# Two selective scans: rows two steps ahead, the running y summed by TensorE, two du x B products per step on GpSimd

## The edit

GpSimd makes the products of items 5 and 14 in place of 3, 5 and 7. The step size is projected at item 5 and du is made at item 10. The rows of a step are fetched two steps ahead. u and y move in four pieces of positions; y is stored during items 6 to 9 of the next tile's first step, and u is loaded during the last step. TensorE adds the running y to psY as a seventeenth term, and ScalarE copies the sum back at item 5 of the next step. The running y is started at item 15. The diff:

```diff
--- before.py
+++ after.py
@@ -346,15 +346,18 @@
     LATE = 1
     T = 3 * groups
 
-    ON_POOL = (3, 5, 7)
+    ON_POOL = (5, 14)
     NP = len(ON_POOL)
     ND = N - NP
     AHEAD, FORE = 2, 2
 
-    PROJECT, ABS, EXP, RELU, ADD1, SUB1, LN = 7, 8, 8, 8, 9, 9, 10
-    REST, LOG, DT, DU = 9, 10, 11, 12
-    PARAMS, TAKE, BEGIN_Y = 5, 3, 10
+    PROJECT, ABS, EXP, RELU, ADD1, SUB1, LN = 5, 6, 6, 6, 7, 7, 8
+    REST, LOG, DT, DU = 7, 8, 9, 10
+    PARAMS, TAKE, BEGIN_Y = 2, 5, 15
+    PIECES = 4
+    STORE_Y, FETCH = 6, 14
     per_load = 32
+    per_tile = 32 * PIECES
     per_row = 16 * shared
     SPAN = 128 // shared
     RP = C // r_rows if r_rows else 0
@@ -480,9 +483,16 @@
                 sp.dma_start(parm[:], par[j]).then_inc(params_loaded, 16)
                 sp.dma_start(wd[:], wdt[j]).then_inc(params_loaded, 16)
 
-            def load_u(g, j):
+            def piece(m):
+                return slice(m * L // PIECES, (m + 1) * L // PIECES)
+
+            def load_u(g, j, m):
                 for n, (s, z) in enumerate(((0, 64), (64, 128))):
-                    sp.dma_start(u[s:z, :], u_of(g, j, n)).then_inc(u_loaded, 16)
+                    sp.dma_start(u[s:z, piece(m)], u_of(g, j, n)[:, piece(m)]).then_inc(u_loaded, 16)
+
+            def store_y(g, j, m):
+                for n, (s, z) in ((1, (64, 128)), (0, (0, 64))):
+                    sp.dma_start(y_of(g, j, n)[:, piece(m)], yacc[s:z, piece(m)]).then_inc(y_stored, 16)
 
             def load_c(g, i):
 
@@ -501,7 +511,7 @@
                     sp.dma_start(brow[q * SPAN:(q + 1) * SPAN, m % RB, :],
                                  bc_in[g, k, o:o + 1, c * C:(c + 1) * C].to_broadcast([SPAN, C])).then_inc(brow_loaded[m % RB], 16)
 
-            def tile(g, j, nxt):
+            def tile(g, j, nxt, before):
 
                 t = g * 3 + j
                 for i in range(I):
@@ -518,31 +528,43 @@
                             load_brow(g, m + RB)
                         elif nxt:
                             load_brow(nxt[0], m + RB - S * NP)
-                    if n == 0:
-
-                        if s < S - 1:
-                            sp.wait_ge(b_spread, START + (t * S + s) * ND)
-                            load_step(g, s + 1)
-                        elif nxt:
-                            sp.wait_ge(b_spread, START + (t * S + s) * ND)
-                            load_params(nxt[1])
-                            load_step(nxt[0], 0)
-                            load_u(*nxt)
-                sp.wait_ge(y_added, START + t * S + S)
-                for n, (s, z) in ((1, (64, 128)), (0, (0, 64))):
-                    sp.dma_start(y_of(g, j, n), yacc[s:z, :]).then_inc(y_stored, 16)
+                    if n == FETCH and (s + 2 < S or nxt):
+
+                        sp.wait_ge(b_spread, START + (t * S + s + 1) * ND)
+                        if s + 2 < S:
+                            load_step(g, s + 2)
+                        else:
+                            if s + 2 == S:
+                                load_params(nxt[1])
+                            load_step(nxt[0], s + 2 - S)
+                    if before and s == 0 and STORE_Y <= n < STORE_Y + PIECES:
+
+                        sp.wait_ge(y_added, START + t * S)
+                        store_y(*before, n - STORE_Y)
+                    if nxt and s == S - 1 and n % 2 == 0 and n < 2 * PIECES:
+
+                        sp.wait_ge(du_made, START + t * S + S)
+                        sp.wait_ge(y_started, START + t + 1)
+                        load_u(*nxt, n // 2)
 
             load_params(0)
             load_step(0, 0)
-            load_u(0, 0)
+            for m in range(PIECES):
+                load_u(0, 0, m)
             for i in range(CB):
                 load_c(0, i)
             for m in range(RB):
                 load_brow(0, m)
+            load_step(0, 1)
+            before = None
             for g in range(groups):
                 for j in range(3):
-                    tile(g, j, (g, j + 1) if j < 2 else (g + 1, 0) if g + 1 < groups else None)
-            sp.wait_ge(y_stored, START + 32 * T)
+                    tile(g, j, (g, j + 1) if j < 2 else (g + 1, 0) if g + 1 < groups else None, before)
+                    before = (g, j)
+            sp.wait_ge(y_added, START + T * S)
+            for m in range(PIECES):
+                store_y(*before, m)
+            sp.wait_ge(y_stored, START + per_tile * T)
 
         @block.tensor
         def _(pe):
@@ -581,8 +603,17 @@
 
                     pe.wait_ge(y_added, START + t * S + s)
                 pe.wait_ge(p_made, START + t * I + i + 1)
+                if n == N - 1 and s == 0:
+                    pe.wait_ge(y_started, START + t + 1)
                 for x, y in BANKS:
-                    mm = nc.tensor.matmul(psY[:, x:y], ident[:], p[:, n % PB, x:y], start=(n == 0), stop=(n == N - 1))
+                    mm = nc.tensor.matmul(psY[:, x:y], ident[:], p[:, n % PB, x:y], start=(n == 0), stop=False)
+                if n == N - 1:
+
+                    k, c = s // halves, s % halves
+                    v = chunk(yacc[:], k, c)
+                    for x, y in BANKS:
+                        mm = nc.tensor.matmul(psY[:, x:y], ident[:],
+                                              v[:, x // height:y // height, :] if k % 2 else v[:, x:y], start=False, stop=True)
                 mm.then_inc(y_summed, 1)
 
             def ahead_of(t, i, last=False):
@@ -657,11 +688,16 @@
                     act.wait_ge(wm_made, START + i + 1)
                     nc.scalar.activation(w[:], w[:], ACT.Ln).then_inc(ln_made, 1)
 
+            def take_y(t, s):
+                act.wait_ge(y_summed, START + t * I + (s + 1) * N)
+                k, c = s // halves, s % halves
+                nc.scalar.activation(chunk(yacc[:], k, c), as_chunk(psY[:, 0:C], k), ACT.Copy).then_inc(y_added, 1)
+
             def exp_a(t):
                 act.wait_ge(a_bounded, START + t + 1)
                 nc.scalar.activation(A_next[:], A_next[:], ACT.Exp).then_inc(a_exp, 1)
 
-            def tile(t, last):
+            def tile(t, last, first=False):
 
                 act.wait_ge(a_exp, START + t + 1)
                 act.wait_ge(a_made, START + t * I)
@@ -676,15 +712,19 @@
                     act.wait_ge(h_made, START + t * I + i - AB + 1)
                     nc.scalar.activation(a[i % AB][:, 0:C], dt[:, s % 2, :], ACT.Exp,
                                          scale=A[:, s // halves, n:n + 1]).then_inc(a_made, 1)
+                    if n == TAKE and s:
+                        take_y(t, s - 1)
+                    elif n == TAKE and not first:
+                        take_y(t - 1, S - 1)
                     if nxt:
                         if n == PROJECT:
                             project(*nxt)
                         softplus(*nxt, n)
                     if i == BEGIN_Y:
 
-                        act.wait_ge(y_stored, START + 32 * t)
+                        act.wait_ge(y_stored, START + per_tile * t)
                         act.wait_ge(y_added, START + t * S)
-                        act.wait_ge(u_loaded, START + 32 * (t + 1))
+                        act.wait_ge(u_loaded, START + per_tile * (t + 1))
                         nc.scalar.activation(yacc[:], u[:], ACT.Copy, scale=dsum[:]).then_inc(y_started, 1)
                     if s == S - 1 and n == 12 and not last:
                         exp_a(t + 1)
@@ -693,9 +733,11 @@
             project(0, 0)
             for n in range(ABS, LN + 1):
                 softplus(0, 0, n)
-            with act.Fori(0, T - 1) as t:
+            tile(0, False, first=True)
+            with act.Fori(1, T - 1) as t:
                 tile(t, False)
             tile(T - 1, True)
+            take_y(T - 1, S - 1)
 
         @block.gpsimd
         def _(pool):
@@ -720,7 +762,7 @@
                     pool.wait_ge(dt_made, START + i + 1)
                     pool.wait_ge(b_made, START + (i - 1) * ND)
                     if s == 0:
-                        pool.wait_ge(u_loaded, START + 32 * (t + 1))
+                        pool.wait_ge(u_loaded, START + per_tile * (t + 1))
                     k, c = s // halves, s % halves
                     nc.gpsimd.tensor_tensor(as_chunk(du[:, s % 2, :], k), as_chunk(dt[:, s % 2, :], k),
                                             chunk(u[:], k, c), ALU.mult).then_inc(du_made, 1)
@@ -788,17 +830,7 @@
                 nc.vector.tensor_tensor_scan(h[:, n, :], a[i % AB][:, 0:C], b[:, i % BB, :],
                                              0.0 if s % halves == 0 else h[:, n, C - 1:C], ALU.mult, ALU.add).then_inc(h_made, 1)
 
-            def add_y(t, s):
-                dve.wait_ge(y_summed, START + t * I + (s + 1) * N)
-                k, c = s // halves, s % halves
-                if s == 0:
-                    dve.wait_ge(y_started, START + t + 1)
-                else:
-                    dve.wait_ge(y_added, START + t * S + s)
```

(17 more changed lines are left out.)

## The computation

```python
delta = softplus(delta + bias)
def step(h, inp):
    ut, dt, Bt, Ct = inp
    h = exp(dt[..., None] * A) * h + (dt * ut)[..., None] * Bt[:, :, None, :]
    return h, einsum('bkdn,bkn->bkd', h, Ct)
...
y = ys + D * u          # then the four directions are summed
```

## Baseline

| what | value |
|---|---|
| time of the profiled execution | 16385.79 us |
| its span | 16384.0 us |
| TensorE busy, mean granted clock | 11270.1 us (69%), 0.838 |
| VectorE busy | 12070.9 us (74%) |
| ScalarE busy | 6971.5 us (43%) |
| GpSimd busy | 10855.1 us (66%) |
| VectorE y addition, l0s, l1s | 1773 ns x96, 1133 ns x144 |
| VectorE du x B, l0s, l1s | 1198 ns, 864 ns |
| VectorE scan that takes a carry, l0s, l1s | 2340 ns, 1673 ns |
| GpSimd state x C, l0s, l1s | 2353 ns, 1676 ns |

### Its profile

One profiled execution on the slowest core, in us unless ns is written; L12 is line 12 of the kernel. 1 busy time (PEld: TensorE's weight loads), 2 busy tenths in 40 slices (PEclk: granted clock), 3 DMA queues, 4 the chain that ended last, 5 costly groups with the idle time before them and its releaser, 6 DMA issues. The chain is left out here.

```text
span 16384.0 us, 152571 instructions
## 1 busy us (share of the span) xinstructions
PE 11270.1 (69%) x35656; PEld 5616.6 (34%) x35656; DVE 12070.9 (74%) x11212; ACT 6971.5 (43%) x8797; POOL 10855.1 (66%) x5782
## 2 busy tenths in 40 slices
PE   6547767676767777666677777777777776757566
PEld 3322222222222222243333333333333333546345
DVE  2349989898989889644788888888888888242355
ACT  5544444444444444424444444444444444312144
POOL 0029999998989999200799999898998998003200
PEclk7779899898989989767898889888888989857756
DMA  3347777777777777532555555555555555243411
GB/s 100 100 113 178 181 180 180 183 180 181 181 180 180 180 183 180 145 97 70 152 176 173 174 169 174 174 173 172 171 172 170 174 174 187 73 128 107 94 48 51
DMA packets 1034624, 2482.60 MB, mean 152 GB/s; under 512 B 286945, under 2 KB 385513, under 8 KB 1011761
## 3 DMA queue, kind: packets, MB, share of 16 engines
q1 hardware_dynamic: 1033777, 2473.43, 54.9%
HBM read 2234.19 MB, written 238.73 MB: 151 GB/s over the span
## 5 line engine op out<-in xcount | busy, mean ns | idle before, releaser
L746 POOL TENSOR_TENSOR l1s_p<-l1s_h,l1s_c 128x704 f32<-128x704 f32 x2304 | 3829.4, 1676 | 504.0 <-DVE l1s_h L788 308.8
L746 POOL TENSOR_TENSOR l0s_p<-l0s_h,l0s_c 128x1024 f32<-128x1024 f32 x1536 | 3592.8, 2353 | 362.0 <-DVE l0s_h L788 207.8
L585 PE MATMUL l1s_psY<-l1s_p,l1s_ident 128*128 128x512 f32 (+1 forms) x9216 | 3569.5, 521 | 307.1 <-DVE l1s_yacc L799 293.8
L585 PE MATMUL l0s_psY<-l0s_p,l0s_ident 128*128 128x512 f32 x6144 | 3219.2, 656 | 310.0 <-DVE l0s_yacc L799 309.1
L677 ACT ACTIVATE l1s_a<-l1s_dt,l1s_A 128x704 f32<-128x704 f32 x2304 | 1959.6, 851 | 2968.0 <-DVE l1s_h L788 2960.8
L677 ACT ACTIVATE l0s_a<-l0s_dt,l0s_A 128x1024 f32<-128x1024 f32 x1536 | 1716.1, 1118 | 2949.2 <-DVE l0s_h L788 2924.7
L788 DVE TENSOR_TENSOR_SCAN l0s_h<-l0s_a,l0s_h,l0s_b 128x1024 f32<-128x1024 f32 x1152 | 2684.3, 2340 | 23.4 <-POOL l0s_b L734 23.4
L788 DVE TENSOR_TENSOR_SCAN l1s_h<-l1s_a,l1s_h,l1s_b 128x704 f32<-128x704 f32 x1536 | 2554.6, 1673 | 8.3 <-POOL l1s_b L734 8.3
L585 PEld LDWEIGHTS l1s_psY<-l1s_p,l1s_ident 128*128 128x128 f32 x9216 | 1779.1, 213 | 1921.9 <-issue 1377.7
L776 DVE TENSOR_TENSOR l1s_b<-l1s_du,l1s_psB 128x704 f32<-128x704 f32 x1872 | 1618.2, 864 | 742.4 <-PE l1s_psB L575 473.2
L776 DVE TENSOR_TENSOR l0s_b<-l0s_du,l0s_psB 128x1024 f32<-128x1024 f32 x1248 | 1495.1, 1198 | 529.6 <-PE l0s_psB L575 295.3
(11 more groups left out here) (308 smaller groups left out, 14268.9 us busy)
## 6 DMA issues: line engine op xcount, KB each, us to landing
l1s_c<-bc SPq DMA_DIRECT2D x2304, 352.0 KB, 3.7
l0s_c<-bc SPq DMA_DIRECT2D x3072, 256.0 KB, 4.3
l1s_brow<-bc SPq DMA_DIRECT2D x432, 352.0 KB, 4.6
l0s_brow<-bc SPq DMA_DIRECT2D x576, 256.0 KB, 5.2
signs<-l0a_sg SPq DMA_DIRECT2D x32, 768.0 KB, 9.7
l0b_S<-signs SPq DMA_DIRECT2D x16, 1536.0 KB, 12.3
a<-l2b_A SPq DMA_DIRECT2D x16, 1536.0 KB, 5.1
l2c_A<-a SPq DMA_DIRECT2D x32, 768.0 KB, 11.3
```

The lines of the kernel that those rows point to most:

```text
L585: mm = nc.tensor.matmul(psY[:, x:y], ident[:], p[:, n % PB, x:y], start=(n == 0), stop=(n == N - 1))
L746: nc.gpsimd.tensor_tensor(p[:, n % PB, :], h[:, n, :], c_[:, i % CB, :], ALU.mult).then_inc(p_made, 1)
```

## Timing with the edit

The kernel now needs 3.1% more time.

The changed kernel takes 16887.08 us (16872.54 to 16902.84, 4 runs) against 16373.22 us in the runs of before beside it: 1.0313 times the time, 95% interval 1.03 to 1.0326. It is slower by 514 us.

What follows compares the result with a forecast made beforehand. The prediction took VectorE to pace both scans, with idle time mainly from waits for du and B. Its terms, 510 - 295, gave about +200 us; taking somewhat less, it forecast 16530 us, between 16080 and 16820 us.

Steps and rivals of the forecast that it cites:

- VectorE sets the pace of both scans: Both scans: 16 scans, 13 du x B products and one y addition per step leave VectorE little idle time.
- The wait for du goes, and a longer one for the product of state 14 replaces it: GpSimd's item 14 product behind the step-size chain: waits 3.3 us in l0s, 2.3 us in l1s per step; +220 us.
- The stops at tile boundaries go: Tile boundaries, 6 and 12 tiles: early row fetches and spread stores remove most of an estimated 200 us.
- VectorE trades the y addition for a product: VectorE in each step: y addition (1.77 and 1.13 us) replaced by a product (1.20 and 0.86 us), saving about 95 us.
- The wait behind the projection grows: VectorE's 2.62 us wait for B becomes about 4.5 us in l0s, about 0.5 us longer in l1s: +290 us.
- Somewhat less than the sum, as the clock may stay high: Whole kernel: somewhat less than the summed +200 us was taken, since the clock may stay high.
- The strongest way to a faster kernel: GpSimd reaches item 14 in time: 503 us of du waits and 200 us at boundaries go, about 15700 us.
- The four terms: Whole kernel: item 14 wait +220, B waits +290, boundaries 200 saved, y trade 95 saved; about +200 us.

## Afterwards

### Why the prediction was right in its direction and wrong in its size

The main cause of the outcome is the place and number of the du x B products on GpSimd. GpSimd works its instructions in order. The product for state 14 stood behind the four operations of the next step's step size and five products with C, and VectorE's scan of state 14 waited for it in nearly every step: 729 us. With that product made for state 3 instead and nothing else altered the kernel took 16182.71 us in place of 16887.08 us, and with the three products of before (states 3, 5 and 7) 15802.15 us. The kernels that were run part the difference into four pieces:

| from, to | us | step |
|---|---|---|
| kernel before, with the new transfers (rows two steps ahead, u and y in pieces) | 16366.61 to 16197.77 | -169 |
| and the step size two items earlier | to 15554.30 | -643 |
| and y summed by TensorE, copied by ScalarE | to 15802.15 | +248 |
| and products 5, 14 in place of 3, 5, 7: the change | to 16887.08 | +1085 |

The pieces come from three sets of runs, in which before took 16366.61, 16382.73 and 16373.22 us, so each is good to some 16 us, and they add up to 521 us where the change beside its own before cost 514 us. The last 1085 us are 381 us for two products in place of three (states 3 and 5: 16182.71 us), and 704 us for moving one from state 3 to state 14.

The Trainium skill, PSUM — Partial Sum Buffer, section "Engine vs sequencer instructions", says that the queues of ScalarE, VectorE and GpSimd are strict FIFO. The trace agrees: the product began at 3123.74 us, as the operation before it ended, although the du that it reads was made in the step before.

Point by point, as the prediction had it:

- *VectorE sets the pace of both scans; its idle time carries the result.* Right. Between the two profiles, which are 486.8 us apart, its waits grew by 504 us and its busy time in the scans fell by 59 us: 444 us of the difference. Of the other 43 us, 41.5 us are small VectorE operations, once per tile, that took longer (rows in the last section).
- *The wait for du goes, and a longer one for the product of state 14 replaces it: +220 us.* Right in mechanism, and near in size by luck in part. The two kinds of wait went from 503 to 764 us, +261 us. Another 36 us of waits for GpSimd went away, which the prediction did not count. The forecast was 3.3 and 2.3 us per step, and 338.9/95 = 3.6 and 390.3/143 = 2.7 us came. Its 0.8 us per step for l1s was too much by its own figures: the mean wait for du there was 1.78 us without the first, so 2.3 us is 0.5 us more and the term about 175 us.
- *The stops at tile boundaries go: -200 us.* Nearly right: the transfers alone gave -169 us. In the changed kernel the first scan of a tile still stops for 3.4 to 5.0 us at 14 of the 16 boundaries, 58 us in all. The profile shows nothing that these scans wait for.
- *VectorE trades the y addition for a product: -95 us.* It was 59 us, as scans and products each took some 5 ns longer.
- *The wait behind the projection grows: +290 us.* This is the step that failed. With the transfers alone, the waits for B without the boundaries were 555 us; after the change they were 997 us: +442 us. In l0s they went from 2.38 to 4.75 us per step, close to the 4.5 us forecast, but as two waits and not as one long one (2.90 and 3.05 us in one step, ahead of the products for states 6 and 7). In l1s the prediction allowed 0.5 us more per step, and it was 541.2/144 - 326.4/144 = 1.5 us more, which alone is 143 us above it. There too both products wait, for 2.19 and 2.44 us in one step, and the waits went from 134 to 321. The prediction names the two operations that lengthen them, but gives neither a price: the seventeenth term took 3.59 us where y is read with a stride and 1.88 us elsewhere in l0s, and the copy up to 1.98 us. How much each adds was not measured. The two figures of the prediction make 1.88 x 96 + 0.5 x 144 = 252 us and not 290 us besides.
- *Somewhat less than the sum, as the clock may stay high.* It did not. In one step of l0s TensorE's matmuls behind the projection, which add the products of the first two states, ran at a granted clock of 0.56 and took 6.24 us, as slow as before the change (6.17 us), and this discount moved the forecast the wrong way.
- *The strongest way to a faster kernel is that GpSimd reaches item 14 in time.* With the product made for state 3 those waits did go, and the kernel was faster, but by 1.1% and not the 4% that this sentence gave, since the waits for B stayed at 1066 us.

The four terms came to +215 us, and with the smaller number that I took the range ended at 16820 us, 67 us short. What I never priced is what the pieces are worth against each other: starting the step size two items earlier is worth 643 us where GpSimd makes three products, more than the 503 us of du waits in the profile, and the waits for B fell with it, from 555 to 347 us.

### What to carry to other kernels

When an engine is given work, find the place in its order, not only its free time: the product that stood behind a chain of nine operations came late although GpSimd was idle for 16% of the time (504.88 of 600 us busy), and a product of the same size made for state 3 was waited for by nobody. Moving work off the pacing engine pays only if the hand-over adds less waiting than it frees: the y addition cost VectorE 334 us, and moving it to TensorE and ScalarE added 548 us of waits for B.

### What the runs showed of the hardware that was not expected

A wait of TensorE was followed by a low clock, and so by a second wait. In the step of l0s around 3085 us, it had 1.90 us of work in the 3.8 us around the projection (its longest idle time there 1.92 us), and the eight matmuls after that, the products of the first two states, took 6.24 us at a granted clock of 0.56. Eight matmuls of the same shape in the busy part of the same step took 3.60 us at 1.00. The 2.6 us between them are most of the 3.05 us for which item 7 then waited; no run held the clock high to test this. The two stretches (the columns: length, TensorE busy with its instructions, PEclk, DMA share, GB/s):

```profile
3084.80:3088.60 3.80, 1.90 (x3) 0.91 0.52 146
3089.40:3095.50 6.10, 6.10 (x9) 0.56 0.94 229
```

The Trainium skill, TensorE: Matmul & The Clock Gate, section "HAM oscillation — how this bites in real kernels", describes this: idle gaps between groups of matmuls lower the clock for the next group. The trace agrees with it here, with 6.24 against 3.60 us, though the page's example has longer gaps than the 1.92 us here.

TensorE takes the running y at about half the rate where the direction reads it with a stride: in l0s the term took 1.88 us in the four steps of one direction and 3.59 us in those of the next, in turn. These are the seventeenth terms of two steps of the changed kernel in l0s, and the clock (1.00) in the first one's stretch:

```profile
3081.31 3.59 PE L615 MATMUL l0s_psY<-l0s_yacc,l0s_ident 128*128 128x512 f32 x4
...
3142.01 1.88 PE L615 MATMUL l0s_psY<-l0s_yacc,l0s_ident 128*128 128x512 f32 x4
```

```profile
3081.40:3084.80 3.40, 3.40 (x5) 1.00 0.49 158
```

The granted clock was 1.00 in the second one's stretch too.

ScalarE's copy between PSUM and the running y took 1.0 us in one direction of the scan and up to 1.98 us in another, where the positions are taken with a stride (1442 ns in the median, 96 copies of l0s). VectorE's addition spread in the same way, 1.19 to 2.36 us before.

Two small VectorE operations lasted until the GpSimd operation beside them ended. They prepare the next tile's parameters, once per tile, at item 2 of its last step in the changed kernel and at item 5 before:

```profile
3013.47 2.36 POOL L788 TENSOR_TENSOR l0s_p<-l0s_h,l0s_c 128x1024 f32<-128x1024 f32 x1 [1.02 <-DVE l0s_h L830]
...
3014.41 1.47 DVE L807 TENSOR_SCALAR l0s_A_next<-l0s_parm 128x64 f32<-128x64 f32 x1
3015.79 2.37 POOL L776 TENSOR_TENSOR l0s_b<-l0s_du,l0s_brow 128x1024 f32<-128x1024 f32 x1
...
3015.87 2.31 DVE L809 COPY l0s_scale<-l0s_parm 128x4 f32<-128x4 f32 x1
```

The first ends at 3015.88 us and the GpSimd product at 3015.83 us; the copy ends at 3018.18 us and its neighbour at 3018.16 us. Before, at 2933 us, GpSimd's last operation had ended at 2932.64 us, and the two took 0.17 and 0.16 us. Over both scans they went from 6.8 to 48.3 us. With three products on GpSimd and the y addition on VectorE, where GpSimd was busy for 597.62 of 600 us, the first of the two took 4.84 us in the mean in l0s.
